# Masked convolution: the weights' low parts on GpSimd, and the second pair's mask steps earlier in order

**Profile.** How to read it: one execution, slowest core, us unless ns; L and a number is a source line. 1 busy time by engine, 2 the same in 40 slices (tenths; PEclk the granted TensorE clock), 3 DMA queues, 4 the chain that set the end, 5 groups by cost and what they waited for, 6 DMA issues and landing times. The chain is left out here.

```text
span 3622.7 us, 44729 instructions
## 1 busy us (share of the span) xinstructions
PE 3003.0 (83%) x16363; PEld 1961.7 (54%) x16363; DVE 2263.8 (62%) x3448; ACT 1212.4 (33%) x1767; POOL 1374.8 (38%) x1303
## 2 busy tenths in 40 slices
PE   5688888888888888877965574699999999999986
PEld 3377777777777777754544453244444444444444
DVE  4656666666666666667864765666666666666643
ACT  4011111111111111116533343555455455544443
POOL 2377777777777777737950201000000000000000
PEclk8888877878787787778977797699999999999998
DMA  4653333333333333310020020000000000000012
GB/s 123 142 142 105 105 104 105 105 105 104 105 104 105 105 104 105 105 57 1 0 55 8 1 55 4 0 1 1 1 1 1 1 1 1 1 1 1 1 24 79
DMA packets 147446, 196.04 MB, mean 54 GB/s; under 512 B 93540, under 2 KB 106822, under 8 KB 146823
## 3 DMA queue, kind: packets, MB, share of 16 engines
q0 software_dynamic: 55296, 151.07, 14.2%
q1 hardware_dynamic: 92039, 43.43, 5.1%
HBM read 172.90 MB, written 21.50 MB: 54 GB/s over the span
## 5 line engine op out<-in xcount | busy, mean ns | idle before, releaser
L699 POOL DMA_INDIRECT g_corners<-corner_table,g_index x1152 | 1092.9, 949 | 438.7 <-issue 350.6
L865 PE MATMUL g_turned<-ident,g_weighted 128*128 128x128 f32 (+1 forms) x5120 | 815.1, 332 | 150.0 <-DVE g_weighted L716 150.0
L865 PEld LDWEIGHTS g_turned<-ident,g_weighted 128*128 128x128 f32 (+1 forms) x5120 | 784.7, 236 | 215.6 <-DVE g_weighted L716 159.0
L2129 DVE TENSOR_REDUCE a_piece_max<-a_pieces 128x1 f32<-128x1024 f32 x492 | 602.1, 1224 | 359.3 <-PE a_pieces L1948 356.8
L2097 ACT ACTIVATE a_probs<-a_scores 128x1024 f32<-128x1024 f32 x512 | 503.3, 1020 | 581.1 <-PE a_scores L2024 580.5
L1980 PE MATMUL a_outs<-a_probs,a_value 128*64 128x512 f32 x2048 | 495.7, 605 | 0.0
L716 DVE TENSOR_TENSOR g_weighted<-g_corners,g_weight_now 128x2304 f32<-128x2304 f32 x128 | 326.9, 2554 | 109.4 <-DMA g_corners<-corner_table,g_index 98.5
L916 ACT ACTIVATE g_sample_t<-g_turned 128x512 f32<-128x512 f32 x128 | 76.4, 597 | 951.7 <-PE g_turned L865 951.7
L1934 POOL COPY a_value<-layer_normed 128x1008 f32<-128x1008 f32 x8 | 8.2, 1026 | 974.9 <-PE a_outs L1980 954.6
L2021 PE MATMUL a_scores<-a_query_hh,a_key 128*128 128x512 f32 x1024 | 318.0, 430 | 3.7 <-DVE a_query_hh L2140 1.9
L873 PE MATMUL g_product<-g_w_conv,g_sample_t 128*128 128x64 f32 (+1 forms) x1280 | 187.8, 284 | 107.6 <-ACT g_sample_t L918 107.6
(11 more groups left out here) (332 smaller groups left out, 3409.3 us busy)
## 6 DMA issues: line engine op xcount, KB each, us to landing
g_corners<-corner_table,g_index POOLq DMA_INDIRECT x1152, 2.7
corner_table<-deform_normed SPq DMA_DIRECT2D x256, 64.0 KB, 1.8
e_w<-in_L_ffn_weight_dram SPq DMA_DIRECT2D x3, 2080.0 KB
load_x<-in_x_dram SPq DMA_DIRECT2D x4, 1024.0 KB, 7.3
out_dram<-store_x SPq DMA_DIRECT2D x16, 256.0 KB, 2.0
e_sel<-in_sel_dram SPq DMA_DIRECT2D x3, 512.0 KB
w_proj<-in_proj_dram SPq DMA_DIRECT2D x1, 768.0 KB, 4.8
c_blocks<-in_conv_w_dram SPq DMA_DIRECT2D x1, 576.0 KB
```

Source lines behind the costliest of these rows:

```text
L699: pool.indirect_dma_start(corners[r][:, t].rearrange("p k c -> p (k c)"), None, rows[s], bass.IndirectOffsetOnAxis(ap=index_now[r][:, t:t ...
L865: mm = pe.matmul(turned[0:part, h * P:(h + 1) * P], weighted[s % 2][:, n, at], k.ident[:], start=(n == 0), stop=(n == 3))
L2129: dve.tensor_reduce(piece_max[:, a, h:h + 1], banks.rearrange("p e q -> p (e q)"), AX_X, ALU.max, negate=True).then_inc(done, 1)
```

**Starting point.**

| what | value |
|---|---|
| median of 3 runs (lowest to highest) | 3624.66 us (3616.12 to 8155.11) |
| the profiled execution's own time | 3624.48 us |
| its span | 3622.7 us |
| granted TensorE clock, mean of the execution | 0.867 of full speed |
| the masked convolution, by windows: norm, first mask, first pair's planes | 1979 to 2028 us, PE busy 9.82, DVE 41.09, ACT 22.20, POOL 18.46 us |
| batches 0 to 3, roughly | 2028 to 2060 us, PE busy 24.35, DVE 19.47, ACT 7.51, POOL 0.00 us, clock 0.88 |
| from the second mask into the second pair's planes | 2060 to 2080 us, PE busy 16.28, DVE 14.70, ACT 11.11, POOL 7.49 us, clock 0.91 |
| the other batches | 2080 to 2139 us, PE busy 54.70, DVE 42.57, ACT 27.21 us, clock 0.97 |
| convolution's matmuls L1733, 288 of them | 83.4 us busy, 438 ns each |

**Computes.**

```python
def _ln_c(v, eps=1e-06):                      # layer norm over the 64 channels
    m = jnp.mean(v, axis=1, keepdims=True)
    s = jnp.var(v, axis=1, keepdims=True)
    return (v - m) / jnp.sqrt(s + eps)

def _L2_conv_ref(x, weight, bias):            # TILE = 32, THRESHOLD = 1e-06
    x_sp = x * _tile_mask(x)                  # a 32 x 32 tile counts if its largest |x| over all channels is above THRESHOLD
    y = jax.lax.conv_general_dilated(x_sp, weight, window_strides=(1, 1), padding=((1, 1), (1, 1)), dimension_numbers=('NCHW', 'OIHW', 'NCHW'))
    return y + bias[None, :, None, None]

x = x + _L2_conv_ref(_ln_c(x), L2_conv_weight, L2_conv_bias)
```

**Change tried.** Three things change in the masked convolution. The subtractions that make the low parts of the weights go from VectorE to GpSimd, between its centring of the first four groups and of the last four. On VectorE the first pair's inversion and mask steps move ahead by one group of sums each, and the last group's sums go behind the first scaling. The second pair's maxima, inversion and scaling go from the end of batch 0 ahead of batch 0; its reduction by tile stays in batch 1 and its mask in batch 2, but ahead of the batch's additions, and the mask is applied in batch 2, not 3. On TensorE the product that spreads the second mask goes from the end of batch 3 to behind its first convolution. Besides, the helper for centring is written out in place of a loop, for all layers that use it.

```diff
@@ -105,11 +105,13 @@
         with dve.Fori(0, GROUPS) as g:
             sum_group(dve, g)
 
+    def centre_group(pool, g):
+        pool.wait_ge(mean_ready, g + 1)
+        pool.tensor_tensor(cols(n.centred, g), cols(k.X, g), spread(mean, g), ALU.subtract).then_inc(centred_ready, 1)
+
     def gpsimd_centre(pool):
-        with pool.Fori(0, GROUPS) as g:
-            pool.wait_ge(mean_ready, g + 1)
-            pool.tensor_tensor(cols(n.centred, g), cols(k.X, g), spread(mean, g), ALU.subtract)\
-                .then_inc(centred_ready, 1)
+        for g in range(GROUPS):
+            centre_group(pool, g)
 
     def half_of(buf, h):
         return buf[:, h * HALF * GT:(h + 1) * HALF * GT]
@@ -187,7 +189,7 @@
 
     n.vector_sums, n.gpsimd_centre, n.scalar_squares = vector_sums, gpsimd_centre, scalar_squares
     n.vector_rstd, n.vector_scale, n.vector_normalise, n.wait_unit = vector_rstd, vector_scale, vector_normalise, wait_unit
-    n.average, n.square, n.deviations = average, square, deviations
+    n.average, n.square, n.deviations, n.centre_group = average, square, deviations, centre_group
     n.sum_group, n.variance, n.add_eps, n.invert, n.scale_group = sum_group, variance, add_eps, invert, scale_group
     return n
 
@@ -1505,7 +1507,17 @@
 
         @block.gpsimd
         def _(pool):
-            ln.gpsimd_centre(pool)
+            for g in range(4):
+                ln.centre_group(pool, g)
+            pool.wait_ge(weight_set, 2)
+            for i in range(2):
+                if i:
+                    pool.wait_ge(weight_low_set, 1)
+                pool.tensor_tensor(weight[half_rows(i), :, C:P], blocks[half_rows(i), :, half_rows(i)],
+                                   weight[half_rows(i), :, 0:C].bitcast(F32), ALU.subtract).then_inc(weight_low_set, 1)
+            pool.wait_ge(weight_low_set, 2)
+            for g in range(4, 8):
+                ln.centre_group(pool, g)
             for b in range(B):
                 for margin in (planes[:, b, :, 0:PADH:PADH - 1, :], planes[:, b, :, 1:1 + HH, 0:PADH:PADH - 1]):
                     pool.memset(margin.bitcast(F32), 0.0).then_inc(margins_set, 1)
@@ -1598,25 +1610,22 @@
             ln.variance(dve, 3)
             ln.add_eps(dve, 0)
             largest_of(0, 1)
+            ln.invert(dve, 0)
+            largest_scaled(0)
             ln.sum_group(dve, 4)
             dve.wait_ge(const_in, 48)
 
             dve.memset(bias[C:P, :], 0.0).then_inc(bias_set, 1)
-            dve.wait_ge(weight_set, 2)
-            for i in range(2):
-                dve.tensor_tensor(weight[half_rows(i), :, C:P], blocks[half_rows(i), :, half_rows(i)],
-                                  weight[half_rows(i), :, 0:C].bitcast(F32), ALU.subtract).then_inc(weight_low_set, 1)
-            ln.invert(dve, 0)
-            largest_scaled(0)
+            take_by_tile(0)
             ln.sum_group(dve, 5)
-            take_by_tile(0)
+            make_mask(0)
             ln.sum_group(dve, 6)
-            make_mask(0)
-            ln.sum_group(dve, 7)
             apply_mask(0)
             dve.wait_ge(masked, 1)
             for g in range(4):
                 ln.scale_group(dve, g)
+                if g == 0:
+                    ln.sum_group(dve, 7)
                 if g:
                     low(2 * g - 2)
                     low(2 * g - 1)
@@ -1625,24 +1634,22 @@
             for g in range(4, 8):
                 ln.variance(dve, g)
             ln.add_eps(dve, 1)
+            largest_of(1, 0)
+            largest_of(1, 1)
+            ln.invert(dve, 1)
+            largest_scaled(1)
             for b in range(BATCHES):
                 for u in units_in(b):
                     low(u)
-                if b == 3:
+                if b == 1:
+                    take_by_tile(1)
+                if b == 2:
+                    make_mask(1)
                     apply_mask(1)
                 halves(b)
                 centre(b)
                 if b:
                     variance(b - 1)
-                if b == 0:
-                    largest_of(1, 0)
-                    largest_of(1, 1)
-                    ln.invert(dve, 1)
-                    largest_scaled(1)
-                if b == 1:
-                    take_by_tile(1)
-                if b == 2:
-                    make_mask(1)
             variance(BATCHES - 1)
 
         @block.scalar
@@ -1756,6 +1763,8 @@
                 convolve(2 * b)
                 if b:
                     turn_back(2 * b - 1)
+                if b == 3:
+                    spread_mask(1)
                 for u in units_in(b):
                     turn_unit(u)
                 convolve(2 * b + 1)
@@ -1764,8 +1773,6 @@
                     turn_largest(1)
                 if b == 2:
                     turn_by_tile(1)
-                if b == 3:
-                    spread_mask(1)
             turn_back(2 * BATCHES - 1)
```

**Estimate beforehand.** The prediction took TensorE, waiting for VectorE's second-pair mask steps, to set the end of the masked convolution's batches; 12.3 us there plus 1.2 us in the front made 13.5 us, from 3,624.66 to 3,611 us, range 3,600 to 3,620 us.

**Outcome.** New time over old: 0.9966, so close to no change.

The change makes the kernel a little faster: 3,605.98 us median of 10 runs (3,601.90 to 3,612.15) against 3,621.14 us of the kernel before in the same 10 rounds. The ratio is 0.9966 with a 95% interval of 0.9956 to 0.9976, that is 12.3 us (8.7 to 15.9) of 3,621. One execution of the kernel before took 8,155.11 us; the ratio leaves it out, and it goes by all the other runs and not by the two medians, which lie 15.2 us apart.

What follows compares the result with a forecast made beforehand.

Steps and rivals of the forecast that it cites:

- the front: Masked convolution, before the first convolution: VectorE loses the weights' subtractions and a wait goes, counted at 1.2 us.
- TensorE's three waits: Between the convolutions, TensorE's waits for VectorE's steps towards the second pair's mask: all go, 9.5 us in all.
- the slow convolutions behind two of them: In the batches, convolutions taking 3.73 and 3.90 us instead of 2.44 after two waits: expected to go, 2.8 us.
- VectorE's 4.50 us of idle time: Before the first halves arrive: takes the second pair's maxima, inversion and scaling; first batch's additions move by about 1 us.
- its rival that the subtractions for the weights run long: GpSimd's subtractions delay its second-half centring, VectorE stands at the mask: some 5 us more, 3,630 us; no separate chance.
- a wait of 1.53 us: In the front, VectorE's wait for sums, given as the fifth group's: expected to go, basis of the 1.2 us estimate.
- the chain of mean, centring and square: In the front, by turns on ScalarE and GpSimd: paces the front once the wait goes, and is not shortened.
- The other layers' loops: Centring loops written out in the other stages: counted as nothing.

**Why the prediction held, and which step of it missed.**

The main cause is the one that was named: TensorE no longer waits for VectorE's steps towards the second pair's mask. Moving those steps alone gave a ratio to the kernel before of 0.9967 (0.9956 to 0.9978), the whole change 0.9966 (0.9956 to 0.9976), and all the rest without them 0.9991 (0.9981 to 1.0001). 3,611 us with 3,600 to 3,620 were forecast, 3,605.98 us were measured; of the 5 us between, 3.5 are that the kernel before itself measured 3,621.14 us in these rounds and not 3,624.66. The gain was forecast as 13.5 us, all of it in the masked convolution; the timed runs show 12.3 (8.7 to 15.9), and windows of that stage 10.7 (155.8 us for 166.5; the prediction's 176 us for the stage took in the start of the next layer). That the sum lies so near is luck in part: to batch 8 the batches fell 3.65 us short of it, and the front (from the stage's first sum to the first convolution) gave 0.87 us over.

TensorE's three waits (5.62, 1.51 and 2.34 us) and the slow convolutions behind two of them were counted at 9.5 and 2.8 us, 12.3 in all. From the first convolution to the start of batch 4 the kernel lost 10.64 us, and the convolution there took 2.43 us for 3.90, 1.47 less: 12.1 us. That step held, and so did its reason: all three waits are gone, and the convolution that opens batch 4 has a granted clock of 1.00 for 0.53. (The 2.8 us go with the clock, and so with the execution: ahead of batch 8 every kernel waits 3.4 us, and the convolution behind took 3.19 us before, 3.56 after and 2.45 with the second pair's steps put back.) VectorE's 4.50 us of idle time ahead of the first additions took up the maxima and the inversion, and the additions began 0.6 us later, counted from the first convolution, where 1 us was guessed.

The step that missed is the one that stopped there: the sum puts what the earlier mask sets off behind it at nothing, so that the whole 12.3 us stay. By batch 8 only 8.65 us were left (58.27 us for 66.92). The mask now comes while VectorE works on batch 2, not while it has nothing to do, so that GpSimd's four scalings fall on three VectorE operations: mean, centring and variance took 1.80, 2.35 and 1.16 us for 0.17, 0.69 and 0.17, 4.3 us more in all; before, one of them met the scalings and took 1.38 us, 1.2 more. The mean ended at 2041.18 us, when GpSimd's second scaling did (2041.15; its first two took 3.77 us from 2037.38). Behind these operations stand the low parts of the second pair's planes. They began 9.53 us after the convolution that opens batch 4, as before (9.47), while TensorE came for them 1.5 us sooner: it waited 2.08 us for 0.56, and a convolution behind took 4.19 us for 2.46, at a granted clock of 0.50. With GpSimd's scalings left out the three operations had their short times, the low parts began after 6.80 us, the wait was 0.35 us and the convolution took 2.46; the way from the first convolution to batch 8 took 53.7 us for 58.3, and the stage 3.7 us less. That is read from the traces; the times, 0.9956 (0.9942 to 0.9970) against 0.9966 (0.9956 to 0.9976), cannot tell the two kernels apart. The prediction had looked at GpSimd in the front only, in its rival that the subtractions for the weights run long and hold up the centring. They did no harm there: the two took 2.87 us together and ended 2.6 us ahead of the next mean.

The Trainium skill, in "SBUF — State Buffer", section "Who interferes with whom", says that a VectorE instruction with two inputs in SBUF contends with a GpSimd instruction that reads SBUF, that one in a 2-port mode contends too (a scalar operation such as the mean can enter one), and that a reduction does not. The trace agrees: the centring and the variance, with two inputs in SBUF, were held up (2.35 and 1.16 us), the mean too (1.80; in which mode it ran no row shows), while the reduction ahead of it took 0.69 us and the addition of a PSUM and an SBUF input 0.69 us, with GpSimd scaling all the while.

The front, where VectorE loses the subtractions for the weights and a wait of 1.53 us was to go, was counted at 1.2 us and gave 2.07. That wait went, but it was the sixth group's, and not the fifth's as the prediction has it: counted from the first sum, the fifth mean comes 1.1 us later than before, and the sixth group's centring starts 1.07 us sooner. The rest is small, and against the prediction's view that the chain of mean, centring and square is not shortened: with the loop written out each following centring starts 0.2 us sooner, and the last group's centring took 1.90 us for 2.51, as VectorE's scaling no longer falls on it. The loop alone, written out in the kernel before, gave 0.5 us in the front.

The other layers' loops were counted as nothing. That is nearly so: with the loops written out GpSimd comes to its last centring 0.9 us sooner in the first layer, 0.3 in the first expert layer and 0.1 in the last layer's attention, counted from each one's first sum. The times alone leave 0 to 8 us for all loops together. The profiled execution's further gain in the first expert layer, 6.4 us, is no part of the change: a kernel with the loops untouched had it as well, at the same granted clock of 0.80.

**What to carry to other kernels.**

When a step is moved out of a wait, look at what it releases, and on which engine that then runs: here an earlier mask let GpSimd scale beside a busy VectorE, and 3.5 of 12.1 us went back. Idle time of one engine just ahead of another's wait for it was the place for the work that the wait is for; the trace shows both as brackets. And when two single profiled executions differ by more than the timed runs, cut them by stage: a stage that the change does not touch shows what the clock alone does.

**What the runs showed of the hardware that was not expected.**

Two VectorE instructions of 128 x 8 elements, 0.17 us each alone, took 1.80 and 1.16 us beside GpSimd's scalings: their length goes by what was left of GpSimd's instruction (1.90 us undisturbed), not by their own size. When the first began, the scaling then running had 1.77 us left, and when the second began, 1.13. GpSimd is held up in turn: its fourth scaling, begun while VectorE's centring ran, took 2.35 us.

The same code of the first expert layer took 108.8 us in the kernel before and 102.2 in the one that moves the second pair's steps alone, at granted clocks of 0.72 and 0.80; why the clock was lower in the one execution stays open. In one stretch of that layer, 24.60 us at 0.78 before and 20.20 us at 1.00 after the change, only TensorE's busy time differs:

```profile
1936.30:1960.90 24.60, 18.37 (x482) 13.73 (x481) 2.88 (x8) 6.14 (x9) 0.00 (x0) 0.78 0.01 3
```

```profile
1931.60:1951.80 20.20, 14.08 (x483) 11.33 (x482) 2.88 (x8) 6.21 (x9) 0.00 (x0) 1.00 0.01 3
```

VectorE's and ScalarE's busy times agree to 0.1 us; TensorE's falls from 18.37 to 14.08.
